# The first contexts in pieces, x after the third context, and the products made from x spread differently among the contexts

### What does this kernel compute?

```python
x = x + attention(layernorm(x), ctx_1024, ctx_1024, mask)   # x: 16 x 100 x 128, ctx: 16 x 1444 x 128
x = x + experts(layernorm(x))                               # 8 experts, 128 -> 2*512 -> 128

def attention(q, k, v, mask):
    Q, K, V = heads(linear(q, wq)), heads(linear(k, wk)), heads(linear(v, wv))   # 16 heads of 8
    attn = jnp.where(mask, -jnp.inf, Q @ K.T / dk)          # no softmax
    y = q + linear(merge(attn @ V), wo)
    return layernorm(y) * ln_g + ln_b

def experts(h):
    route = softmax(h @ router_w + router_b)
    out = for each row: its best expert e, (silu(a) * g) @ w2[e], with a, g = split(h @ w1[e])
    return out * max(route)
```

### What does the change do?

SyncE loads batch 1 in two pieces, as batch 0 was (the first piece of batch 0 is four columns of 128 context rows, that of batch 1 five); the first part of x is issued after context 2 and the second after the parameters. TensorE multiplies zeros five times in place of eight. The products made from x move later among the context products: nine products of context 3 stand ahead of the first `xT_of`, and context 4 begins right behind `router_mean`. ScalarE and VectorE take their steps in the new order.

```diff
     SLOTS, OUTS = FIXED, 8
     AHEAD = 2
     BLANK = 3
-    FIRST_PART = 4
+    BEGIN = (4, 5)
     MASKS = 4
     assert E <= 8 and EXTRA < EXTRA_MAX and sum(SIZES) == B and max(SIZES) == GB
 
...
         rest_zeroed, rest_in = sem("rest_zeroed"), [sem(f"rest_in{g}") for g in range(NG)]
         x_in = [sem(f"x_in{g}") for g in range(NG)]
         ctx_in = [sem(f"ctx_in{s}") for s in range(RING)]
-        ctx_begun = sem("ctx_begun")
+        ctx_begun = [sem("ctx_begun0"), sem("ctx_begun1")]
         mask_in = [sem(f"mask_in{n}") for n in range(MASKS)]
         w1_in = [sem(f"w1_in{e}") for e in range(E)]
         w2_in = [sem(f"w2_in{e}") for e in range(E)]
...
                 sp.dma_start(w1_sb[:, e, :], w1[e]).then_inc(w1_in[e], 16)
                 sp.dma_start(w2_sb[:, e, :], w2[e]).then_inc(w2_in[e], 16)
 
-            sp.dma_start(ctx_sb[:, 0, 0:FIRST_PART * CW], ctx_rows[0][:, 0:FIRST_PART * CW]).then_inc(ctx_begun, 16)
-            sp.dma_start(ctx_sb[:, 0, FIRST_PART * CW:FULL * CW], ctx_rows[0][:, FIRST_PART * CW:FULL * CW]).then_inc(ctx_in[0], 16)
+            def load_in_two(b):
+                at = BEGIN[b] * CW
+                sp.dma_start(ctx_sb[:, b, 0:at], ctx_rows[b][:, 0:at]).then_inc(ctx_begun[b], 16)
+                sp.dma_start(ctx_sb[:, b, at:FULL * CW], ctx_rows[b][:, at:FULL * CW]).then_inc(ctx_in[b], 16)
+
+            load_in_two(0)
             load_rest(0)
-            load_ctx(1)
+            load_in_two(1)
+            load_ctx(2)
             load_x(0)
-            load_ctx(2)
-            load_x(1)
             load_ctx(3)
             sp.dma_start(par[:, :], params[:, :]).then_inc(par_in, 16)
+            load_x(1)
             load_x(2)
             load_ctx(4)
             load_rest(1)
...
                     act_.wait_ge(act_ready, t - 1)
                 act_.activation(gate_s[:, t % 2, :], bank_g[0][:, :], ACT.Silu).then_inc(silu_done, 1)
 
+            keep_gram(0)
             normalise_x(0)
-            keep_gram(0)
             keep_xT(0)
-            normalise_x(1)
+            keep_gram(1)
             widen()
             column_sums(0)
             keep_q(0)
+            column_sums(1)
+            normalise_x(1)
             keep_xT(1)
+            outer(0)
             normalise_x(2)
-            keep_gram(1)
-            column_sums(1)
             keep_q(1)
             blank_tiles()
             keep_xT(2)
-            outer(0)
+            normalise_x(3)
             keep_q(2)
-            normalise_x(3)
+            keep_c(0)
             keep_xT(3)
-            keep_c(0)
             keep_q(3)
+            keep_gram(2)
             squares(0)
-            keep_gram(2)
             column_sums(2)
             see_mask(0)
             keep_gram(3)
...
 
             count_x(0)
             shift_x(0)
-            count_x(1)
-            shift_x(1)
             v.wait_ge(par_in, 16)
             step.done(v.tensor_scalar(bk_s2[:, :], bk_col, float(S2), None, ALU.mult))
             v.tensor_scalar(bq_dk[:, :], bq_col, 1.0 / DK, None, ALU.mult).then_inc(consts_ready, 1)
...
             step.then()
             step.done(v.tensor_scalar(woZ[:, 0:D], woT, wo_mean[:, 0:1], None, ALU.subtract))
             step.done(v.tensor_scalar(boC[:, :], bo_rows[0:S], bo_mean[:, 0:1], None, ALU.subtract))
-            count_x(2)
+            count_x(1)
             v.wait_ge(wz_done, 1)
             v.tensor_copy(woZ[:, D:ZW], ps_wz).then_inc(woZ_ready, 1)
             step.done(v.tensor_copy(row_consts[:, :], ps_rows))
...
                 v.scalar_tensor_tensor(out=out_sb[:, t % OUTS, :], in0=ps_y[t % 2], scalar=slots[:, s, GATE:GATE + 1],
                                        in1=slots[:, s, 0:D], op0=ALU.mult, op1=ALU.add).then_inc(out_ready, 1)
 
+            shift_x(1)
             take_parts(0)
+            take_u(0)
+            count_x(2)
+            prepare(0)
             shift_x(2)
+            take_m(0)
+            count_x(3)
             take_parts(1)
-            count_x(3)
             shift_x(3)
-            take_u(0)
-            prepare(0)
-            take_m(0)
             take_parts(2)
             prepare(1)
             take_parts(3)
...
                 pair = b // 2
                 to = bank_g[pair % 2][:, (b % 2) * CW:(b % 2 + 1) * CW]
                 rows_of = ctx_sb[:, b % RING, :].rearrange("p (c d) -> p c d", d=CW)
-                if b == 0 and start == 0:
-                    pe.wait_ge(ctx_begun, 16)
-                elif start == 0 or (b == 0 and start == FIRST_PART):
+                if b < 2 and start == 0:
+                    pe.wait_ge(ctx_begun[b], 16)
+                elif start == 0 or b < 2:
                     pe.wait_ge(ctx_in[b % RING], 16 * (b // RING + 1))
                     if b >= 4 and b % 2 == 0:
                         pe.wait_ge(gram_kept, pair - 1)
...
                 last.then_inc(y_done, 1)
 
             pe.wait_ge(idle_set, 2)
-            stay_busy(bank_c, 8)
-            gram_of(0, 0, FIRST_PART)
-            gram_of(0, FIRST_PART)
-            gram_of(1)
+            stay_busy(bank_c, 5)
+            for b in range(2):
+                gram_of(b, 0, BEGIN[b])
+                gram_of(b, BEGIN[b])
             gram_of(2)
-            gram_of(3, 0, 3)
+            gram_of(3, 0, 9)
             xT_of(0)
-            gram_of(3, 3, 6)
+            gram_of(3, 9)
             router_mean()
+            gram_of(4, 0, 3)
+            router_mean_g()
             q_of(0)
-            gram_of(3, 6, 8)
-            router_mean_g()
-            xT_of(1)
-            gram_of(3, 8, 10)
+            gram_of(4, 3, 6)
             router_columns()
             part_of(0)
-            gram_of(3, 10)
+            u_of(0)
+            gram_of(4, 6, 9)
+            xT_of(1)
+            gram_of(4, 9)
             q_of(1)
             part_of(1)
 
-            gram_of(4, 0, 5)
-            u_of(0)
+            gram_of(5, 0, 3)
+            m_of(0)
             xT_of(2)
-            gram_of(4, 5, 9)
-            m_of(0)
+            gram_of(5, 3, 6)
             q_of(2)
             part_of(2)
-            gram_of(4, 9)
-            gram_of(5, 0, 3)
+            c_of(0)
+            gram_of(5, 6, 9)
             xT_of(3)
-            c_of(0)
-            gram_of(5, 3, 7)
+            gram_of(5, 9)
             q_of(3)
             part_of(3)
-            gram_of(5, 7, 10)
+            gram_of(6, 0, 3)
             o_of(0)
-            gram_of(5, 10)
-            gram_of(6)
+            gram_of(6, 3)
             gram_of(7)
 
             gram_of(8, 0, 4)
```

### Where does the old version spend its time?

How to read it: one execution, slowest core, us unless ns; L and a number is a source line. 1 busy time by engine, 2 the same in 40 slices (tenths; PEclk the granted TensorE clock), 3 DMA queues, 4 the chain that set the end, 5 groups by cost and what they waited for, 6 DMA issues and landing times. The chain is left out here.

```text
span 138.5 us, 3211 instructions
## 1 busy us (share of the span) xinstructions
PE 127.0 (92%) x1078; PEld 120.1 (87%) x1078; DVE 78.3 (57%) x351; ACT 64.3 (46%) x206; POOL 55.5 (40%) x83
## 2 busy tenths in 40 slices
PE   6989999999999999999997899896999999999930
PEld 2879997989999999998996799895999999999920
DVE  6215374681977957695544878837357934423420
ACT  4003677764567659342665856343234453335100
POOL 5004513300126068548821242773876252244250
PEclk9999999999999999999999999999999999999996
DMA  4999999999999999999994500010171021620100
GB/s 131 334 307 360 325 284 247 306 315 353 407 360 261 371 306 282 397 411 408 418 410 142 138 4 0 18 34 17 53 170 59 19 76 34 207 113 5 35 10 16
DMA packets 11908, 28.20 MB, mean 204 GB/s; under 512 B 1917, under 2 KB 5409, under 8 KB 11888
## 3 DMA queue, kind: packets, MB, share of 16 engines
q1 hardware_dynamic: 9216, 23.61, 51.8%
q10 hardware_dynamic: 1328, 2.67, 5.7%
q0 software_dynamic: 1344, 1.67, 3.9%
HBM read 24.65 MB, written 3.65 MB: 204 GB/s over the span
## 5 line engine op out<-in xcount | busy, mean ns | idle before, releaser
L1096 PE MATMUL bank_g<-ctx_sb 128*128 128x129 f32 x352 | 47.4, 281 | 0.7 <-DMA ctx_sb<-ctx_rows 0.6
L1096 PEld LDWEIGHTS bank_g<-ctx_sb 128*128 128x128 f32 x352 | 43.4, 194 | 1.7 <-DMA ctx_sb<-ctx_rows 1.0
L1231 PE MATMUL bank_g<-h2T,w_sb 128*128 128x128 f32 x288 | 37.3, 277 | 1.8 <-DVE actT L970 1.7
L1231 PEld LDWEIGHTS bank_g<-h2T,w_sb 128*128 128x128 f32 x288 | 34.8, 192 | 2.5 <-DVE actT L970 2.2
L584 ACT ACTIVATE gate_s<-bank_g 128x512 f32<-128x512 f32 x18 | 10.8, 598 | 28.0 <-PE bank_g L1231 28.0
L431 POOL DMA_INDIRECT out<-out_sb,slots x16 | 15.6, 976 | 17.4 <-DVE out_sb L979 15.5
L423 POOL DMA_INDIRECT token_rows<-rows,place_i x16 | 16.8, 1048 | 12.9 <-DVE place_i L902 9.5
L970 DVE TENSOR_TENSOR actT<-gate_s,bank_g 128x512 f32<-128x512 f32 x18 | 12.3, 684 | 17.0 <-PE bank_g L1231 12.1
L476 ACT ACTIVATE xln<-x_sb,x_nb,x_rstd 100x128 f32<-100x128 f32 x16 | 6.6, 482 | 11.5 <-DVE x_nb L745 11.5
L407 POOL TENSOR_SCALAR r_var<-sq_sum 100x4 f32<-100x4 f32 (+1 forms) x5 | 1.0, 200 | 23.5 <-ACT square L545 23.5
L1243 PE MATMUL bank_c<-w_sb,actT 128*128 128x128 f32 (+1 forms) x72 | 9.7, 278 | 0.2 <-issue 0.2
(11 more groups left out here) (173 smaller groups left out, 200.0 us busy)
## 6 DMA issues: line engine op xcount, KB each, us to landing
ctx_sb<-ctx_rows SPq DMA_DIRECT2D x15, 709.5 KB, 11.4
w_sb<-w SPq DMA_DIRECT2D x8, 512.0 KB, 13.2
mask_sb<-mask SPq DMA_DIRECT2D x8, 315.9 KB, 12.8
w_sb<-w SPq DMA_DIRECT2D x8, 256.0 KB, 13.1
token_rows<-slots ACTq DMA_DIRECT2D x1, 1584.0 KB, 20.8
slots<-token_rows SPq DMA_DIRECT2D x18, 66.0 KB, 1.9
w_sb<-w ACTq DMA_DIRECT2D x2, 512.0 KB, 3.5
x_sb<-x SPq DMA_DIRECT2D x4, 224.0 KB, 10.3
```

The source lines that it names most:

```text
L1096: pe.matmul(to, rows_of[:, c, 0:D], rows_of[:, c, :], start=(c == 0), stop=False)
L1231: last = pe.matmul(bank_g[part][:, c * P:(c + 1) * P], w1_sb[:, t % E, at:at + P], h2T[:, t % 2, :], start=True, stop=True)
```

### How long did it take before?

| what | before |
|---|---|
| median of 3 runs | 142.02 us (140.62 to 142.46) |
| profiled execution, time | 140.29 us |
| profiled execution, span | 138.5 us |
| TensorE busy | 127.0 us, 92% of the span |
| VectorE / ScalarE / GpSimd busy | 78.3 / 64.3 / 55.5 us |
| TensorE busy in 40 to 60 us | 19.73 of 20.00 us |
| DMA share from 8 to 60 us | 1.00 to 1.04 |
| mean granted TensorE clock | 0.99 of full speed |

### What was expected?

TensorE, busy for 92% of the span, was taken to bound the kernel. At most 1.6 us gained less 1.8 us given back at context 4 was taken as -0.4 us, giving 141.6 us, range 140.2 to 143.0 us.

### Did it help?

The kernel now needs 2.3% more time.

The changed kernel takes 144.53 us in the median (142.76 to 149.41 us, 10 runs) and the kernel before 141.47 us on the same chips (139.64 to 143.16 us, 10 runs). The ratio is 1.0232, with a 95% interval of 1.017 to 1.0294; it is taken from the fast runs of each kernel alone (within 1.5% of its shortest), so it is not the ratio of the two medians. The prediction was 141.6 us with a range up to 143.0 us.

A forecast was written before the change was run, and what follows sets the result against it.

The forecast's parts named there:

- The earlier start: TensorE's first context products: five products of zeros end at about 3.5 us, so contexts begin about 1.0 us sooner.
- the wait for context 1: TensorE's wait of 0.64 us before context 1's products; it should mostly go, making the gain at most 1.6 us together.
- The wait for context 4: TensorE wants context 4 at about 16.1 us, but it lands at about 17.9 us; 1.8 us given back.
- two shorter waits: TensorE's waits for contexts 1 and 2, estimated at about 0.7 us together, coming out of the 1.8 us.
- The order of its products by itself costs nothing: On TensorE, reordering products alone has no cost; the end moves only by what TensorE gains or loses early.
- the first 20 us: Start of TensorE's work; the kernel's end moves by what TensorE gains or loses there.
- The sum: Over TensorE's start: 1.6 us gained less 1.8 us given back at context 4, taken as -0.4 us, noise included.
- The transfers as a gain: At the first contexts: context 1's first piece lands sooner, x leaves contexts 1 and 2, mostly removing a 0.64 us wait.
- The strongest way to the other side: Context 4 and the later x both hold TensorE up, 2 us more than counted; time 144.0 us.
- A chance of 0.10: Whole kernel: the probability given to its being slower by over 2%.

### Why was the prediction wrong?

The main cause of the 3.06 us is that TensorE comes to context 4 before it has landed, and stands idle for it: 3.66 us in one profile of the changed kernel (the longer execution, 146.86 us) and 1.62 us in another (the shorter, 143.31 us). When TensorE took the first queries, the router's products and the first `u_of` ahead of context 4, the kernel took 141.88 us, 1.20 us over the kernel before; when the transfer was issued ahead of two parts of x instead, with the order of work on every engine kept, it took 141.99 us, 1.01 us over. Either way about 2 of the 3.06 us are gone by the medians; by the ratios, 1.0102 and 1.0137 in place of 1.0232, it is about half. The rest is, by the traces, waits of TensorE for what the other engines make from x; in the shorter profile they are 2.3 us, more than its wait for context 4, against 1.2 us gained by the earlier start.

Point by point:

- **The earlier start: right in kind, a little large.** It was put at 1.0 us, and 1.6 us with the wait for context 1. The contexts did begin at 3.6 to 3.7 us in place of 4.66 us, and context 1 was not waited for. But in the shorter profile the products of the first context ran longer: its 11 full products took 4.26 us in place of 3.18 us (from 3.58 and from 4.66, both to 7.84 us), so that the whole 1.08 us was lost. Still, with the wait for context 1 gone, the changed kernel is 1.2 to 1.4 us ahead at the start of context 2's last product (13.20 and 12.97 against 14.39 us).
- **The wait for context 4: foreseen, but sized by the wrong row.** It was put at 1.8 us, counted with two shorter waits, from a landing at 17.9 us: the issue of this transfer at 6.48 us and the median of 11.4 us over 15 contexts. In the trace of the kernel before this very transfer took 13.3 us from issue to landing, with the same data ahead of it in another order. By that it lands at 19.8 us, the wait is 3.7 us, and the prediction's own sum gives 144.1 us (142.0 less 1.6 and 3.7 more). In the changed kernel context 4 was taken up at 18.4 us in the shorter profile and at 20.9 us in the longer.
- **"The order of its products by itself costs nothing": the step that failed.** With the new orders alone, and transfers and zeros as before, the kernel took 145.59 us against 140.68 us. Its wait for context 4, which the prediction had in its sum, was 1.45 us; its waits for what is made from x, which the sum had not, were 2.4 us, against 0.15 us in the kernel before. In the changed kernel they are 2.1 us in the longer profile and 2.3 us in the shorter, there all between 23.9 and 35.4 us, behind the first 20 us to which the prediction gave the whole effect. The changed lists of VectorE and ScalarE put the counting and normalising of the second to fourth parts of x later, close to the moment at which TensorE wants them: the count of the second part began at 12.77 us before and at 20.15 us in the shorter profile, where TensorE came to the second transposes at 23.95 us and the rows were done at 24.81 us. The count now stands behind a product of TensorE's own, the router's second mean, so a sooner TensorE does not shorten this wait: it was 0.91 us with the wait for context 4 and 0.91 us without it. In the two kernels whose wait for context 4 was gone the waits for x stayed, 2.4 and 2.8 us, and those kernels are still 1.0 to 1.4% slower than before. That these waits hold the rest is read from the traces; no run took them away alone.
- **The sum.** It was wrong as written: 1.6 us gained and 1.8 us given back is a loss of 0.2 us, and it was set down as a gain of 0.4 us. In the shorter profile: 1.2 us ahead after context 2, then 1.6 us for context 4 and 2.3 us for x, where the kernel before had 0.15 us, makes 2.6 us behind. The first product of the experts is 3.1 us behind (81.17 against 78.08 us) and so is the end of the span (141.6 against 138.5 us). About half a microsecond is in no wait that the trace names.
- **The clock: not foreseen, and not the main cause.** In the longer profile the granted clock was at half, 0.50, from about 22 to 25 us, behind the 3.66 us of idleness. The Trainium skill's page "TensorE: Matmul & The Clock Gate", section "What's actually happening", has the clock follow how busy TensorE has been; the trace agrees, as TensorE had worked for 1.28 of the 4 us from 16 to 20 us. From the first product of context 4 to the last of context 6 this profile took 23.64 us and the shorter one, at full clock, 23.10 us, so the fall cost about 0.5 us; a wait of 0.91 us for x, which the shorter one has there, is gone in the slower products. With products of zeros in the wait the clock stayed full there, and the kernel still took 145.14 us. The longest execution, 149.72 us, had a mean clock of 0.932; the shortest, 143.31 us, had 0.995 and was slower than before all the same.
- **The transfers as a gain: wrong in the old order.** With batch 1 in two pieces, x later and five products of zeros alone, the kernel took 147.26 us: the first transposes waited 1.78 us for x, the router's second mean 1.56 us, and then the clock was at half up to 32 us. The new order does repair that, by wanting x later; it pays for it by wanting context 4 sooner and by the later work on x.

The strongest way to the other side, named with 144.0 us, was context 4 and the x that comes later, both holding TensorE up. Its time came, 144.53 us, but only half of its mechanism: the later waits for x are for work on VectorE, GpSimd and ScalarE, not for x on its way, so the closeness is in part luck. A chance of 0.10 was too little for it, with the 13.3 us of context 4's own transfer in the trace.

### What carries over to other kernels?

Where the transfers fill the queue, as here from 8 to 40 us with a DMA share of 1.03, an engine that starts sooner can simply meet the queue: for each stage, put the time at which the data lands beside the time at which the new order wants it, and keep work whose data is already there between the two. Take the landing from that transfer's own row, not from the median of its kind: 13.3 against 11.4 us was the difference here. A new order of one engine's work is also a new order of its suppliers; read the chain through every engine that makes an operand, not only the engine that is full. When a transfer is waited for, first look for what stands ahead of it in the queue and isn't wanted yet: moving one issue ahead of 448 KB removed the wait here.

### What did the runs show that was not expected?

The clock column reads 1.00 from the first microsecond, yet the first products of zeros took 0.45 us each (8 in 3.60 us) where the same products in mid-kernel took 0.23 us (13 in 2.97 us): the first microseconds run at about half rate without the column showing it. How long this lasts differs: behind five products of zeros the 11 full products of the first context took 4.26 us in one profile and 2.98 us in another, behind eight 3.18 us in the kernel before. Whether fewer products of zeros make it longer is not shown; no run changed their number alone.

The same issue at 6.5 to 6.7 us was taken up 11.9 us later in one execution and 14.2 us later in another, with the same transfers ahead of it. In the 12 us from 8 to 20 us the transfers moved 338 GB/s in the first and 306 GB/s in the other, both at a DMA share above 1; what makes that difference stays open. The Trainium skill's page "DMA: Bandwidth & Descriptors", section "Queues, rings and completion order", has each DMA engine take its descriptors in the order of the ring; the runs agree: the wait of 1.62 to 3.66 us was gone when context 4 was issued ahead of two parts of x.
